# The seam between the last attention batch and the quantised feed-forward stage: waits per chunk of up weights, second tile's transposes and gated products moved, four banks for the last scores

## The edit

In the last two groups of the last batch the scores go through four banks instead of two; a score tile then waits for the exponential of four tiles before. The first tile's products wait for each chunk of the up weights on its own instead of for all of them, and the wait for the attention's last output comes at chunk 1. The transpose of the second tile's rows moves from behind the first tile's chunk 3 to ahead of it, with the ScalarE copy and the VectorE step that belong to it. In the second tile the gated products of chunks 0 and 1 are put ahead of the two halves of the first tile's rounding, one ahead of each; for this the first two tiles of VectorE's loop are written out. The semaphores of the `x` loads are used a second time for the up chunks.

```diff
                     if last and g in (2, 4, 6):
-                        load_weights(UW, 1, g // 2 - 1, uw_in)
+                        load_weights(UW, 1, g // 2 - 1, x_up_in[g // 2 - 1])
...
+        BBANK_END = [bank[6], bank[7], bank[0], bank[1]]
...
-                                nc.scalar.activation(PB[:, tp, 2 * h + j, :], BBANK[j], ACT.Exp,
+                                src = BBANK_END[(2 * h + j) % 4] if last and g >= G - 2 else BBANK[j]
+                                nc.scalar.activation(PB[:, tp, 2 * h + j, :], src, ACT.Exp,
...
-            def b_slot(n, g, tp, h, j):
-
-                pe.wait_ge(exp_ok, n * 2 * HG + (2 * h + j + 1))
+            def b_slot(n, g, tp, h, j, end):
+
+                if end and (g, tp) == (G - 2, 0) and (h, j) == (1, 0):
+                    pe.wait_ge(max_ok, B * G * HG * 2)
+                wide = end and ((g, tp) != (G - 2, 0) or h >= 2)
+                pe.wait_ge(exp_ok, n * 2 * HG + (2 * h + j + 1) - (2 if wide or (end and h == 1) else 0))
...
-            tile(0, 0, first=True)
+            gate(0, 0)
+            up_x(1, 1)
+            gate(0, 1)
+            gate(0, 2)
+            hi_x(1, 1)
+            gate(0, 3)
+            act_up(act, QH, 1, hq[:, 0, :], he)
...
             def gates(n, p, first):
                 pe.wait_ge(QX.t_lo, n + 1)
                 for c in range(FCH):
+                    if first:
+                        pe.wait_ge(x_up_in[c], 16 + 32)
+                        if c == 1:
+                            pe.wait_ge(x3_ok, 1)
+                    if c == FCH - 1 and first:
+                        t_x(1, 1)
...
             t_x(0, 0)
-            pe.wait_ge(x3_ok, 1)
             pe.wait_ge(gw_in, 32 * FCH)
-            pe.wait_ge(uw_in, 32 * FCH)
             gates(0, 0, True)
-            t_x(1, 1)
             pe.wait_ge(dw_in, 32 * FCH)
...
             hidden(0, 0, 0)
+            x_second(1, 1)
             hidden(0, 0, 1)
-            x_second(1, 1)
             hidden(0, 0, 2)
+            x_third(1, 1)
             hidden(0, 0, 3)
-            x_third(1, 1)
             h_first(0, 0)
-            with dve.Fori(0, TT // 2 - 1) as j:
+
+            def tile_end(n, p):
+                x_second(n + 1, p)
+                hidden(n, 1 - p, 2)
+                h_third(n - 1, (0, 1))
+                hidden(n, 1 - p, 3)
+                x_third(n + 1, p)
+                h_first(n, 1 - p)
+                h_third(n - 1, (2, 3))
+                add(n - 1, bank[6])
+
+            def tile(n, p):
+                x_first(n + 1, p)
+                h_second(n - 1, p, 0)
+                h_second(n - 1, p, 1)
+                hidden(n, 1 - p, 0)
+                hidden(n, 1 - p, 1)
+                tile_end(n, p)
+
+            x_first(2, 0)
+            hidden(1, 1, 0)
+            h_second(0, 0, 0)
+            hidden(1, 1, 1)
+            h_second(0, 0, 1)
+            tile_end(1, 0)
+            tile(2, 1)
+            with dve.Fori(1, TT // 2 - 1) as j:
```

More of the change, by code:

```diff
@@ L91, in carve @@
             return v
-        x_in = [sem(f"x_in{b}") for b in range(B)]
+        x_up_in = [sem(f"x_up_in{b}") for b in range(B)]
         ctx_in = sem("ctx_in")
@@ L295, in a_sync @@
             for b in range(B):
-                sp.dma_start(X[:, b * R:(b + 1) * R, :], x_rows[:, b * R:(b + 1) * R, :]).then_inc(x_in[b], 16)
+                sp.dma_start(X[:, b * R:(b + 1) * R, :], x_rows[:, b * R:(b + 1) * R, :]).then_inc(x_up_in[b], 16)
             for h in range(2):
@@ L617, in a_vector @@
             for b in range(B):
-                dve.wait_ge(x_in[b], 16)
+                dve.wait_ge(x_up_in[b], 16)
                 row_moments(link, b, bnst)
@@ L1392, in c_sync @@
             sp.wait_ge(b_mm, B * G * 4 * HG)
-            load_weights(UW, 1, FCH - 1, uw_in)
+            load_weights(UW, 1, FCH - 1, x_up_in[FCH - 1])
             sp.wait_ge(pv_mm, B * G * 2)
@@ L1535, in a_slot @@
                     ins.then_inc(a_mm, 1)
-            def b_slot(n, g, tp, h, j):
-                pe.wait_ge(exp_ok, n * 2 * HG + (2 * h + j + 1))
+            def b_slot(n, g, tp, h, j, end):
[3 more added lines that the diff above has]
+                pe.wait_ge(exp_ok, n * 2 * HG + (2 * h + j + 1) - (2 if wide or (end and h == 1) else 0))
                 t = HALF * tp + j
-                nc.tensor.matmul(BBANK[j], KS[:, g, t * P:(t + 1) * P], QS[:, g * HG + h, :],
+                nc.tensor.matmul(BBANK_END[(2 * h + j) % 4] if end else BBANK[j], KS[:, g, t * P:(t + 1) * P], QS[:, g * HG + h, :],
                                  start=True, stop=True).then_inc(b_mm, 1)
@@ L1568, in batch @@
                                        lambda: pe.wait_ge(qk_in[(g + 2) % G], (b if g < G - 2 else b + 1) * (16 * 6) + 16 * 6), True, (0,))
-                            b_slot(n, g, tp, h, 0)
+                            b_slot(n, g, tp, h, 0, last and g >= G - 2)
                             if ahead:
                                 a_slot(u + 2, (g + 2) % G, tp, h, None, True, (1,))
-                            b_slot(n, g, tp, h, 1)
+                            b_slot(n, g, tp, h, 1, last and g >= G - 2)
                             if h % 2:
@@ L1828, in build @@
         gw_in = sem("gw_in")
-        uw_in = sem("uw_in")
         dw_in = sem("dw_in")
@@ L2030, in hi_h @@
                                      ACT.Copy).then_inc(QH.t_hi, 1)
-            def tile(n, p, first=False):
+            def tile(n, p):
                 gate(n, 0)
@@ L2036, in tile @@
                 gate(n, 2)
-                if not first:
-                    hi_h(n - 1, 0)
-                    hi_h(n - 1, 1)
+                hi_h(n - 1, 0)
+                hi_h(n - 1, 1)
                 gate(n, 3)
                 hi_x(n + 1, 1 - p)
-                if not first:
-                    hi_h(n - 1, 2)
-                    hi_h(n - 1, 3)
+                hi_h(n - 1, 2)
+                hi_h(n - 1, 3)
                 act_up(act, QH, n + 1, hq[:, p, :], he)
             hi_x(0, 0)
-            tile(0, 0, first=True)
+            gate(0, 0)
[5 more added lines that the diff above has]
+            act_up(act, QH, 1, hq[:, 0, :], he)
             with act.Fori(0, TT // 2 - 1) as j:
@@ L2197, in d_vector, with tile @@
             hidden(0, 0, 0)
+            x_second(1, 1)
             hidden(0, 0, 1)
-            x_second(1, 1)
             hidden(0, 0, 2)
+            x_third(1, 1)
             hidden(0, 0, 3)
-            x_third(1, 1)
             h_first(0, 0)
-            with dve.Fori(0, TT // 2 - 1) as j:
+            def tile_end(n, p):
[7 more added lines that the diff above has]
+                add(n - 1, bank[6])
+            def tile(n, p):
+                x_first(n + 1, p)
[12 more added lines that the diff above has]
+            with dve.Fori(1, TT // 2 - 1) as j:
                 link.restart()
                 for p in range(2):
[L2207 to L2220, removed]
+                    tile(j * 2 + (p + 1), p)
             link.restart()
```

## What the kernel has to compute

```python
def _L1_xattn_ref(q, k, v):            # 32 query heads of 16, 8 key heads, per batch of 512 rows
    scores = jnp.einsum('bkgsd,bktd->bkgst', qh, kh) / scale
    weights = jax.nn.softmax(scores, axis=-1)
    out = jnp.einsum('bkgst,bktd->bkgsd', weights, vh)

def _L1_ffn_ref(x, gate_w, up_w, down_w):
    def _mx_dequant(t):                # blocks of 32 along the last dim
        scales = jnp.maximum(max_abs / 448.0, 1e-30)
        q = (blocks / scales[..., None]).astype(jnp.float8_e4m3fn).astype(jnp.float32)
        return (q * scales[..., None]).reshape(rows, feat)
    gate = _mx_linear(x2d, gate_w)     # _mx_dequant(x2d) @ _mx_dequant(w).T
    up = _mx_linear(x2d, up_w)
    h = jax.nn.silu(gate) * up
    return _mx_linear(h, down_w)

x = x + jnp.tanh(g_xattn[1]) * _L1_xattn_ref(_layernorm(x, axis=-1), ctx_512, ctx_512)
x = x + jnp.tanh(g_ffn[1]) * _L1_ffn_ref(_layernorm(x, axis=-1), L1_ffn_gate_w, L1_ffn_up_w, L1_ffn_down_w)
```

## The kernel as it stood

| | |
|---|---|
| median of three runs | 1751.89 us (1750.47 to 1754.99) |
| profiled execution, span | 1756.7 us |
| TensorE busy | 1501.7 us, 85% |
| VectorE busy | 1230.0 us, 70% |
| ScalarE busy | 748.8 us, 43% |
| GpSimd busy | 485.4 us, 28% |
| last scores of the attention (window 1174 to 1200) | 26.0 us |
| first tile's gate and up products begin | 1208.13 us |
| from there to the end, 16 tiles | 548.6 us |

### One profiled run, no edit

How to read it: one execution, slowest core, us unless ns; L and a number is a source line. 1 busy time by engine, 2 the same in 40 slices (tenths; PEclk the granted TensorE clock), 3 DMA queues, 4 the chain that set the end, 5 groups by cost and what they waited for, 6 DMA issues and landing times.

```text
span 1756.7 us, 24137 instructions
## 1 busy us (share of the span) xinstructions
PE 1501.7 (85%) x8146; PEld 714.2 (41%) x8146; DVE 1230.0 (70%) x2140; ACT 748.8 (43%) x1348; POOL 485.4 (28%) x460
## 2 busy tenths in 40 slices
PE   3378787781999999279989999998899999999998
PEld 1145444441555655113222233223444544544544
DVE  6887666527788987699988787864665565555555
ACT  4563435113455554247666677673212222222221
POOL 2423222200576665611000000000233323323222
PEclk8588898995999999579999999999999999999999
DMA  4321222114465554564300202118000000000000
GB/s 148 105 68 38 62 62 62 44 31 124 145 186 179 177 183 139 156 118 92 54 8 17 45 1 47 32 26 143 0 1 0 24 0 0 24 0 0 24 12 12
DMA packets 114810, 113.79 MB, mean 65 GB/s; under 512 B 59416, under 2 KB 87320, under 8 KB 114720
## 3 DMA queue, kind: packets, MB, share of 16 engines
q1 hardware_dynamic: 106448, 89.64, 19.6%
q0 software_dynamic: 5680, 18.62, 3.8%
q10 hardware_dynamic: 2592, 4.39, 0.7%
HBM read 59.26 MB, written 31.20 MB: 51 GB/s over the span
## 4 chain that ended last, share of the span: by engine, by line
PE 62%; DVE 20%; issue 6%; ACT 5%; POOL 3%; DMA 3%; SPq 1%; DVEq 0%; ACTq 0%; POOLq 0%
PE PS L2089 18%; PE PS L937 10%; PE PS L2112 9%; PE PS L952 6%; PE PS L1552 5%; PE PS L1541 4%; DVE WORK L1680 4%; PE PS L1532 4%; PE PS L2102 2%; ACT BIG L1450 1%; POOL WORK L1938 1%; PE PS L927 1%; DMA WORK<-in_L_ffn_sw_dram 1%; DMA WORK<-in_L_ffn_w_dram 1%; DVE WORK L656 1%
## 5 line engine op out<-in xcount | busy, mean ns | idle before, releaser
L2089 PE MATMUL PS<-BIG 128*128 128x512 f16 x1536 | 341.6, 383 | 9.8 <-DVE BIG L2167 4.6
L1680 DVE TENSOR_REDUCE WORK<-PS 128x2 f32<-128x1024 f32 x256 | 304.5, 1218 | 50.2 <-PE PS L1532 49.7
L1450 ACT ACTIVATE BIG<-PS 128x512 f32<-128x512 f32 x512 | 278.6, 599 | 104.2 <-PE PS L1541 101.6
L2089 PEld LDWEIGHTS PS<-BIG 128*128 128x128 f16 x1536 | 151.2, 99 | 191.6 <-issue 10.1
L1532 PE MATMUL PS<-BIG 128*128 128x512 f16 x512 | 200.4, 399 | 27.7 <-DVE WORK L1680 18.3
L1541 PE MATMUL PS<-BIG 128*128 128x512 f16 x512 | 195.5, 384 | 8.5 <-ACT BIG L1450 4.0
L937 PE MATMUL PS<-BIG,WORK 128*128 (+1 forms) x1128 | 180.2, 317 | 14.3 <-DVE WORK L972 9.7
L2112 PE MATMUL PS<-BIG 128*128 128x512 f16 x768 | 173.8, 379 | 1.8 <-DVE BIG L2187 1.8
L2025 ACT ACTIVATE WORK<-PS 128x512 f32<-128x512 f32 x64 | 38.2, 597 | 307.0 <-PE PS L2089 307.0
L2167 DVE SCALAR_TENSOR_TENSOR BIG<-PS,WORK 128x512 f32<-128x512 f32 x64 | 44.1, 690 | 142.1 <-ACT WORK L2025 142.1
L937 PEld LDWEIGHTS PS<-BIG,WORK 128*128 128x128 f16 x1128 | 109.8, 99 | 79.4 <-issue 22.4
(11 more groups left out here) (250 smaller groups left out, 2220.2 us busy)
## 6 DMA issues: line engine op xcount, KB each, us to landing
wdq_scratch<-WORK SPq DMA_DIRECT2D x48, 256.0 KB, 2.3
WORK<-in_L_ffn_w_dram SPq DMA_DIRECT2D x32, 352.0 KB, 3.6
y_scratch<-WORK SPq DMA_DIRECT2D x39, 256.0 KB, 2.0
BIG<-BIG SPq DMA_DIRECT2D x96, 64.0 KB, 2.3
X<-in_x_dram SPq DMA_DIRECT2D x4, 1024.0 KB, 9.1
WORK<-in_L_ffn_w_dram SPq DMA_DIRECT2D x16, 256.0 KB, 2.7
WORK<-in_L_ffn_gate_w_dram SPq DMA_DIRECT2D x16, 256.0 KB, 3.2
WORK<-in_L_ffn_up_w_dram SPq DMA_DIRECT2D x16, 256.0 KB, 3.3
```

Source lines behind the costliest of these rows:

```text
L1450: nc.scalar.activation(PB[:, tp, 2 * h + j, :], BBANK[j], ACT.Exp, scale=SOFT_SCALE).then_inc(exp_ok, 1)
L1680: v.tensor_reduce(MXU[:, g % 2, c:c + 2], APAIR[h % 2], AX_X, ALU.max, negate=True).then_inc(max_ok, 1)
L2089: ins = nc.tensor.matmul(bank[b], fxT[:, p, a, k * P:(k + 1) * P], w[:, c, l, k, :], start=(i == 0), stop=(i == 3 * KD - 1))
```

## Forecast, written ahead of the run

No engine was taken to be full at the seam: a chain of hand-overs, then TensorE's own products, sets the time. Terms -3.5 - 1.6 - 2.1 = -7.2 us gave 1744.7 us, range 1740.5 to 1749.5.

## Measured

New time over old: 0.9955, so close to no change.

The changed kernel took 1743.09 us (median of six runs, 1741.64 to 1745.06), against 1751.55 us for six runs of the kernel before. The ratio is 0.9955, 95% interval 0.9943 to 0.9968, which is 7.9 us less (5.6 to 10.0).

The account below looks back on a forecast made before the run.

Parts of the forecast that it names:

- way to a slower kernel: Shifted order leaves a 1 us wait in each of the 14 later tiles, giving 1758.7 us; chance of slower 0.05.
- Four banks: Last two groups' scores: about five of eight fours of exponentials lose their 0.72 us wait for TensorE, -3.5 us.
- The wait for the last up chunk: First tile: products, released at 1208.13 by the last up chunk's load, need not wait for it after rows ready at 1206.42, -1.6 us.
- The second tile's earlier start: Second tile's transpose leaves the path, so its products follow the first tile's end at once instead of 2.1 us later, -2.1 us.
- its inner waits: Second tile: 4.63 us wait for the gated product shrinks to about 1.5, about 4 us appears before chunk 3; net 0 +- 1.5 us.
- The clock: TensorE loses some 2 to 2.6 us to slow products after each pause; expected to stay, at the start and the new wait.
- this case: First pause becomes too short for slow products at the last stage's start: 2 us more gained, not in the sum.
- the new wait inside the second tile: TensorE waits about 4 us at the transposes ahead of chunk 3 for GpSimd's second 3.64 us pass, slow products behind.

## Review

### Why the forecast of the time held, and which steps of it did not

The forecast was 1744.7 us, 7.2 us less; 1743.1 us was measured, 7.9 us less by the ratio (5.6 to 10.0). Between the first score of the last two groups and the end of the second tile's up products the trace of the changed kernel is 8.78 us shorter. The main cause is the hand-over of the last scores: with four banks instead of two ScalarE waits less for TensorE, and the last two groups of scores took 20.13 us instead of 23.50. Next come TensorE's clock at the start of the last stage (2.27 us in the traces), the load wait there (1.6) and VectorE's new order in the second tile (1.0 to 1.5). The forecast's way to a slower kernel, a wait left behind in every later tile, did not come: from the end of the second tile's up products both kernels take the same 494.4 us.

- **Four banks, forecast -3.5 us.** The last two groups took 3.37 us less. With two banks put back into the changed kernel they took 23.50 us again, and by the ratios 3.0 us of gain (1.2 to 4.7) were left of 7.9. The size was right, its working only in part: the forecast took five idle times of 0.72 us (3.6 by the product) and no other gain. ScalarE's idle time fell by 2.53 us, from 4.62 to 2.09, since waits of 0.18 to 0.66 us stay in the first half; the other 0.84 us came from its busy time, four exponentials taking 2.06 us where they had taken 2.16. That the two add up to nearly the forecast is luck.
- **The wait for the last up chunk, forecast -1.6 us.** The rows were ready 1.7 us before the products began; now it is 0.1. Made alone on the kernel before, the waits per chunk shortened the stretch by 1.61 us. Taken away from the changed kernel they cost that one trace only 0.54 us, since with four banks the last score, and so the load, comes 0.3 us earlier against the rows, and from that score to the first product it took 7.3 us instead of 8.0. By the ratios that kernel lost more, 4.0 us of gain (1.8 to 6.5) being left of 7.9; where the rest went its one trace does not show. Terms of one seam need not add up backwards.
- **The second tile's earlier start, forecast -2.1 us; its inner waits, forecast 0 +- 1.5 us.** This step failed in its split, while its sum was about right. Leaving out the slow first products (2.27 us), the stretch from the first product of the stage to the end of the second tile's up products went from 51.93 us to 50.50: 1.4 us for both together, not 2.1. And the credit goes to the new order of the gated products: with the transpose back in its old place and the gated products in the new order the same stretch takes 50.40 us, also without its slow products (1.49 us), so the earlier start is worth nothing there; with the transpose moved and the gated products in their old order it takes 51.50, 0.48 of which is a wait for the down weights. The second tile's chunk 3 waits for a chain that starts with the first tile's last gated product: scales on VectorE, 3.78 us on GpSimd, 1.91 on ScalarE, the rounding, then 4.02 on GpSimd. The second tile's earlier start on TensorE does not move that chain, so a start 1.84 us earlier was paid back by 1.94 us inside the tile. The forecast had seen the wait move from chunk 2 (4.63 us, now 1.43) to the transposes (now 4.25 us), but had still counted the earlier start as a gain of its own. What the new order of the gated products saved is little waiting. With the transpose in its old place it took 1.48 us off the second tile: 0.58 of waiting (4.05 us for 4.63), and 0.90 of slow products behind the wait. With the transpose moved it took off 1.00: 0.99 of slow products and 0.48 of the wait for the down weights, less 0.46 of added waiting.
- **The clock, forecast to stay slow at the start.** This step missed: the first tile's 96 products took 23.15 us before, 4.87 us of it at a granted clock of 0.52 (1.0 is 2.4 GHz, the lower level 1.2), and after the change they ran at 1.00 throughout. Before them TensorE had paused 3.5 us, now 1.9. The rows of the kernel before held a sign of it: behind a pause of 1.67 us the second tile's first 48 products ran at full speed (10.53 us), so slow products did not follow each pause. The forecast named this case as 2 us more, if the pause became short enough, but did not count it; 2.27 us were gained in the trace, and that is why 8.78 is more than 7.2. At the new wait inside the second tile the clock did fall, as forecast, but the slow stretch behind it cost 1.7 us, against 2.5 behind the old one.

The windows of TensorE's first products, first in the kernel before and then in the changed one (window, us, busy time of PE, PEld, DVE, ACT, POOL, granted clock, DMA share, GB/s):

```profile
1206.60:1208.13 1.53, 0.00 (x0) 0.03 (x1) 1.53 (x4) 0.00 (x0) 0.00 (x0) 0.50 1.14 148
1208.13:1213.00 4.87, 4.87 (x13) 1.68 (x14) 4.44 (x18) 0.00 (x0) 1.05 (x1) 0.52 1.24 209
```

```profile
1195.53:1200.40 4.87, 4.87 (x23) 2.25 (x24) 4.58 (x15) 0.03 (x1) 0.00 (x0) 1.00 1.38 217
1200.40:1216.60 16.20, 16.20 (x79) 7.62 (x77) 6.70 (x19) 2.91 (x5) 2.10 (x2) 1.00 0.98 188
```

What the clock's share is in an average run stays open. The two profiles of the kernel before, both with a pause of 3.5 us, were both slow (2.27 and 1.69 us lost). Of five kernels with a pause of 1.9 us four ran at full speed, and the one with the transpose in its old place did not (1.49 us lost); a pause of 2.45 us was followed by full speed. So the pause alone does not decide, and seven different kernels with one or two profiles each give no rate. Without the clock the seam is 6.5 us shorter, with it 8.8; the measured 7.9 (5.6 to 10.0) holds both.

The Trainium skill, TensorE: Matmul & The Clock Gate, section "What's actually happening", states that the gate follows how busy TensorE has been of late, and that the point of change shifts from run to run with where the work falls. The traces agree: in two profiles of the kernel before the clock fell at different points of the same work, in the pause of 3.5 us and behind it, and the same 1.91 us pause gave 20.88 us for the 96 products in one kernel and 22.37 in another.

### What to carry to other kernels

Where two engines hand tiles to and fro through two banks, look for a small fixed idle ahead of each batch on the slower one (here 0.72 us ahead of 2.17): free banks take most of it away (here 2.53 of 4.62 us), and the batches themselves can become a little shorter (here 0.84 us over eight). Before crediting an earlier start, follow the last wait of the next stage back to where its chain begins; if that is not the start, the gain turns into waiting. Compare traces from a mark just ahead of the change, since here the first score of the last two groups, ahead of all that the change touches, came 7.5 us earlier in the changed kernel, and 9.3 us apart in two profiles of the kernel before.

### What the runs showed of the hardware that had not been expected

- The clock fell at different places against the same work: in the first profile of the kernel before, it was already at 0.50 in the last 1.5 us of the pause; in the second it stayed at 1.00 through the whole pause and fell only after the products had begun (0.65 over their first 4.9 us).
- VectorE and GpSimd slowed each other in the second tile. In the changed kernel a VectorE step on 128 x 16 elements took 2.77 us, where the next one like it took 0.17, and ended when GpSimd's pass of 3.78 us did; in the kernel before that step took 0.17, but one on 128 x 512 elements took 4.02 us beside the same pass, and 0.45 in the changed kernel. GpSimd's two passes took 3.78 and 4.02 us in the changed kernel and 3.64 each in the kernel before. The rows of the changed kernel:

```profile
1221.65 3.78 POOL L1892 TENSOR_TENSOR BIG<-BIG,WORK 128x2048 f32<-128x2048 f32 x1 [14.95 <-DVE WORK L1881]
1221.96 0.69 DVE L1878 TENSOR_REDUCE WORK<-WORK 128x16 f32<-128x512 f32 x1
1222.69 2.77 DVE L1879 TENSOR_SCALAR WORK<-WORK 128x16 f32<-128x16 f32 x1
...
1225.49 0.17 DVE L1880 TENSOR_SCALAR WORK<-WORK 128x16 f32<-128x16 f32 x1
```

The Trainium skill, SBUF — State Buffer, section "Who interferes with whom", states that these two engines share a pair of ports, held by one of them for a whole instruction, and that a reduction on VectorE does not contend for it. The rows agree: the reduction at 1221.96 kept its 0.69 us beside the same GpSimd pass.
